# Gelu and Relu applied twice by ScalarE, in another order of the steps

**Profiler page.** How to read it: one execution, slowest core, us unless ns; L and a number is a source line. 1 busy time by engine, 2 the same in 40 slices (tenths; PEclk the granted TensorE clock), 3 DMA queues, 4 the chain that set the end, 5 groups by cost and what they waited for, 6 DMA issues and landing times. The chain is left out here.

```text
span 372.1 us, 7497 instructions; the slowest of 8 cores (367.6 to 372.1 us)
## 1 busy us (share of the span) xinstructions
PE 330.2 (89%) x2766; PEld 293.8 (79%) x2766; DVE 245.6 (66%) x705; ACT 206.4 (55%) x532; POOL 153.6 (41%) x184
## 2 busy tenths in 40 slices
...
PEclk9969999999996899999989999998999999999997
...
DMA packets 7764, 13.34 MB, mean 36 GB/s; under 512 B 816, under 2 KB 3888, under 8 KB 7600
## 3 DMA queue, kind: packets, MB, share of 16 engines
...
## 5 line engine op out<-in xcount | busy, mean ns | idle before, releaser
L809 ACT ACTIVATE S<-S,nmax 128x256 f32<-128x256 f32 x128 | 63.6, 499 | 12.8 <-DVE nmax L1071 12.7
L615 POOL TENSOR_TENSOR rstd<-rstd,power 128x2 f32<-128x2 f32 x20 | 16.0, 798 | 104.3 <-DVE rstd L1016 104.1
L1071 DVE CUSTOM_DVE_ANT_0 S<-bank,nb 128x256 f32<-128x256 f32 x128 | 47.4, 418 | 13.8 <-PE bank L1395 13.6
L779 ACT ACTIVATE PT<-bank 128x512 f32<-128x512 f32 x66 | 39.1, 592 | 26.8 <-PE bank L1408 18.1
L1408 PE MATMUL bank<-ident,S 128*128 128x128 f32 x256 | 43.3, 294 | 9.8 <-ACT PT L779 9.5
L1255 PE MATMUL bank<-tTh,WH 128*128 128x256 f32 x176 | 46.4, 295 | 2.5 <-ACT tTh L779 2.4
L1113 DVE TENSOR_TENSOR hl<-hf,hh 128x512 fp32r<-128x512 f32 x31 | 25.0, 810 | 32.2 <-POOL hh L672 32.2
L1257 PE MATMUL bank<-tTh,WL 128*128 128x256 f32 x176 | 45.0, 287 | 0.0
L1408 PEld LDWEIGHTS bank<-ident,S 128*128 128x128 f32 x256 | 30.2, 148 | 17.1 <-ACT PT L779 14.1
L672 POOL TENSOR_SCALAR hh<-hf 128x512 fp32r<-128x512 f32 x31 | 20.7, 668 | 55.0 <-PE bank L1262 20.7
L1255 PEld LDWEIGHTS bank<-tTh,WH 128*128 128x128 f32 x176 | 34.1, 194 | 4.4 <-ACT tTh L779 3.8
...
## 6 DMA issues: line engine op xcount, KB each, us to landing
...
```

The costliest lines, as they stand in the source:

```text
L615: e.tensor_tensor(rstd[:, s, :], rstd[:, s, :], power[:, :], ALU.pow).then_inc(rstd_ok, 1)
L779: e.activation(dst, src, ACT.Copy).then_inc(done, 1)
L809: e.activation(S[:, h % SLOTS, r, :], S[:, h % SLOTS, r, :], ACT.Exp, bias=nmax[:, h % SLOTS, r:r + 1], scale=-1.0, accum_out=rsum[:, r, h ...
L1071: e.tensor_tensor_reduce(S[:, h % SLOTS, r, :], halved(h % 2)[:, r, :], nbias[s][a][:, r, :], 1.0, 3.3e38, ALU.add, ALU.min, nmax[:, h % S ...
```

**Old kernel.**

| | before |
|---|---|
| median of 3 runs | 373.83 us |
| the profiled execution | 373.84 us, its slowest core's span 372.1 us |
| spans of the 8 cores | 367.6 to 372.1 us |
| mean granted TensorE clock of the cores | 0.961 to 0.977 |
| VectorE busy | 245.6 us (66%) |
| ScalarE busy | 206.4 us (55%) |
| GpSimd busy | 153.6 us (41%) |

**Computes.**

```python
# layer 0: pre-norm attention with 8 heads, then an MLP
x1 = residual + (out @ wo + bo)
n2 = _ln(x1, ln2_g, ln2_b)
mlp = jax.nn.gelu(n2 @ w1 + b1, approximate=False) @ w2 + b2      # 256 -> 1024 -> 256
x  = x1 + mlp
# layer 1: attention with 8 heads, add, norm.  layer 2: attention with one head, add, norm
# layer 3: per edge label (4 of them) a mean over neighbours, then a GRU cell, then a norm
agg = jnp.einsum('dbmn,bnh->bmdh', weight, hid).reshape(..., D * H)
out = jax.nn.relu(_linear(agg, Wd, bd))
r = jax.nn.sigmoid(_linear(out, Wri, bri) + _linear(hid, Wrh, brh))
z = jax.nn.sigmoid(_linear(out, Wzi, bzi) + _linear(hid, Wzh, bzh))
n = jnp.tanh(_linear(out, Wni, bni) + r * _linear(hid, Wnh, bnh))
```

**Modification.** ScalarE applies Gelu twice to the same bank, first into the high half (rounded by the write) and then in full into hf; Relu likewise. GpSimd's parts of `up` and `relu` go. VectorE's `up_low` and `relu_low` wait for both results, TensorE's `down` and `gates_out` for the two high activations. The wait for the buffer's last reader (`down` two quarters before) moves from GpSimd to ScalarE. STEPS is replaced by another order of the same steps, shown here at its start. Waits for the split weights go by their place in the list, and VectorE's wait for the mask stands before heads 0 and 1.

```diff
 STEPS = [
-    ("load_x", 0, 0), ("load_ln",), ("stats", 0, "in"), ("first", "q0"), ("centre", 0, "in"), ("norm", 0, "in"),
-    ("load_adj", 0, 0), ("prep_copy", 0), ("first_low", "q0"), ("first_low", "k0"), ("load_cols",),
-    ("load_first", "q0"), ("load_first", "k0"), ("first", "k0"), ("turn", 0, "in"), ("gains",), ("turn_low", 0, "in"),
-    ("load_x", 1, 0), ("load_adj", 1, 0), ("load_first", "v0"), ("prep_bias", 0), ("warm", 22), ("prep_edge", 0),
...
+    ("load_x", 0, 0), ("load_ln",), ("first", "q0"), ("stats", 0, "in"), ("load_first", "q0"), ("load_first", "k0"),
+    ("load_adj", 0, 0), ("load_cols",), ("load_first", "v0"), ("centre", 0, "in"), ("norm", 0, "in"), ("turn", 0, "in"),
+    ("load_x", 1, 0), ("prep_copy", 0), ("first", "k0"), ("first_low", "q0"), ("gains",), ("turn_low", 0, "in"),
+    ("first_low", "k0"), ("prep_bias", 0), ("stats", 1, "in"), ("centre", 1, "in"), ("warm", 22), ("first_low", "v0"),
...
 ]

The rest of the diff:

```diff
@@ -671,15 +670,6 @@
                 e.tensor_scalar(half_hi(t)[:, slot, :], half_f(t)[:, slot, :], 1.0, 0.0, ALU.mult, ALU.add).then_inc(done, 1)
-            def up(s, j):
-
-                if j >= 2:
-
-                    after(down_mm, ("down", s, j - 2))
-
-                wait(up_act, "up", 2, alone=True)
-                high(j % 2, up_hi)
-
             def hidden(s):
@@ -694,12 +684,6 @@
                 wait(agg_ok, "agg", alone=True)
                 high(d % 2, agg_hi)
-
-            def relu(s):
-
-
-                wait(relu_ok, "relu", 2, alone=True)
-                high(0, relu_hi)
             def gates(s):
@@ -730,7 +714,7 @@
                 e.tensor_tensor(mix, mix, n, ALU.add).then_inc(mixed, 1)
             walk(e, t, {"split": split, "prep_copy": prep_copy, "prep_bias": prep_bias, "prep_mask": prep_mask,
-                        "stats": stats, "residual": residual, "up": up, "hidden": hidden, "agg": agg, "relu": relu,
+                        "stats": stats, "residual": residual, "hidden": hidden, "agg": agg,
                         "gates": gates, "cand": cand})
@@ -824,7 +808,12 @@
                 wait(up_mm, "up")
                 if j >= 2:
+                    after(down_mm, ("down", s, j - 2))
+
                     after(up_lo, ("up_low", s, j - 2))
+                for f in range(2):
+                    e.activation(half_hi(t)[:, j % 2, f * D:f * D + D], halved(bk(t, 6 + j % 2))[:, f, :], ACT.Gelu,
+                                 bias=col("b1", 2 * j + f)).then_inc(up_hi, 1)
                 for f in range(2):
                     e.activation(half_f(t)[:, j % 2, f * D:f * D + D], halved(bk(t, 6 + j % 2))[:, f, :], ACT.Gelu,
                                  bias=col("b1", 2 * j + f)).then_inc(up_act, 1)
@@ -871,6 +860,8 @@
                 wait(wd_mm, "wd")
+                for m in range(DC):
+                    e.activation(half_hi(t)[:, 0, m * D:m * D + D], halved(bk(t, 4))[:, m, :], ACT.Relu, bias=col("bd", m)).then_inc(relu_hi, 1)
                 for m in range(DC):
                     e.activation(half_f(t)[:, 0, m * D:m * D + D], halved(bk(t, 4))[:, m, :], ACT.Relu, bias=col("bd", m)).then_inc(relu_ok, 1)
@@ -1063,7 +1054,7 @@
                 if h >= SLOTS:
                     after(turn_p_mm, ("turn_p", s, a, h - SLOTS))
-                if h == 0:
+                if h < 2:
                     masked()
                 after(score_mm, ("pair", s, a, h // 2))
@@ -1101,7 +1092,10 @@
                     wait(stored[s], ("store", s), 16)
-                e.wait_ge(split_lo, WIDE["w1"] // DC)
+                if t.turn == 0:
+
+                    after(split_lo, ("split", "w1", 2))
+                    after(split_lo, ("split", "w1", 3))
                 wait(proj_mm, "proj")
@@ -1115,7 +1109,8 @@
             def up_low(s, j):
-                after(up_hi, ("up", s, j))
+                after(up_hi, ("up", s, j), 2)
+                after(up_act, ("up", s, j), 2)
                 low(j % 2, up_lo)
             def agg_low(s, d):
@@ -1198,7 +1193,8 @@
             def relu_low(s):
-                wait(relu_hi, "relu")
+                wait(relu_hi, "relu", 2)
+                wait(relu_ok, "relu", 2)
                 low(0, relu_lo)
             def gates(s):
@@ -1299,7 +1295,9 @@
                         elif name in ("qk2", "vo2"):
                             e.wait_ge(fold2_lo, ("qk2", "vo2").index(name) + 1)
                         else:
-                            e.wait_ge(split_lo, SPLITS.index(name if name in SPLITS else (name, 0)) + 1)
+                            one = name if name in SPLITS else (name, 0)
+
+                            after(split_lo, ("split", *one))
             def warm(n):
```

More of the change, by code:

```diff
@@ L84 @@
[L84 to L138, removed]
@@ L144 @@
-    ("qk", 1, 0), ("qk_low", 1, 0), ("v", 1, 0), ("pair", 1, 0, 0), ("store", 0), ("cand", 1), ("prep_zero", 1),
-    ("score", 1, 0, 1), ("score", 1, 0, 0), ("proj", 0, "o0"), ("stats", 0, "mid"), ("pair", 1, 0, 1),
-    ("turn_p", 1, 0, 0), ("score", 1, 0, 3), ("centre", 0, "mid"), ("turn_p", 1, 0, 1), ("turn_back", 1),
-    ("score", 1, 0, 2), ("norm", 0, "mid"), ("turn_p", 1, 0, 3), ("stats", 1, "fin"), ("turn", 0, "norm"),
-    ("pair", 1, 0, 2), ("centre", 1, "fin"), ("turn_p", 1, 0, 2), ("turn_low", 0, "norm"), ("up", 0, 0), ("up", 0, 1),
@@ L149 @@
-    ("residual", 0, "mid"), ("up", 0, 2), ("up_low", 0, 0), ("down", 0, 0), ("pv", 1, 0, 3), ("score", 1, 0, 5),
-    ("score", 1, 0, 4), ("pair", 1, 0, 3), ("turn_p", 1, 0, 5), ("up", 0, 3), ("prep_zero", 0), ("norm", 1, "fin"),
-    ("residual", 1, "in"), ("turn_p", 1, 0, 4), ("up_low", 0, 1), ("down", 0, 1), ("score", 1, 0, 6), ("up_low", 0, 2),
-    ("down", 0, 2), ("down", 0, 3), ("up_low", 0, 3), ("score", 1, 0, 7), ("turn_p", 1, 0, 6), ("mlp_sum", 0),
-    ("recip", 1, 0), ("turn", 0, "sum"), ("turn_low", 0, "sum"), ("turn_p", 1, 0, 7), ("recip_turn", 1, 0),
@@ L159 @@
-    ("up_low", 1, 0), ("score", 0, 1, 4), ("up_low", 1, 1), ("down", 1, 0), ("keeps", 0), ("residual", 1, "mid"),
-    ("down", 1, 1), ("down", 1, 2), ("up_low", 1, 2), ("up_low", 1, 3), ("down", 1, 3), ("score", 0, 1, 5),
-    ("turn_p", 0, 1, 4), ("mlp_sum", 1), ("keeps", 1), ("pv", 0, 1, 3), ("pair", 0, 1, 3), ("turn", 1, "sum"),
-    ("score", 0, 1, 6), ("score", 0, 1, 7), ("turn_p", 0, 1, 5), ("residual", 0, "x2"), ("turn_low", 1, "sum"),
-    ("qk", 1, 1), ("turn_p", 0, 1, 6), ("recip", 0, 1), ("recip_turn", 0, 1), ("turn_p", 0, 1, 7), ("qk_low", 1, 1),
@@ L164 @@
-    ("pair", 1, 1, 0), ("score", 1, 1, 1), ("v", 1, 1), ("pv", 0, 1, 7), ("score", 1, 1, 0), ("pair", 1, 1, 1),
-    ("heads", 0, 1), ("residual", 1, "x2"), ("turn_p", 1, 1, 0), ("score", 1, 1, 3), ("heads_low", 0, 1),
-    ("score", 1, 1, 2), ("proj", 0, "o1"), ("stats", 0, "l1"), ("turn_p", 1, 1, 1), ("pair", 1, 1, 2),
-    ("turn_p", 1, 1, 2), ("turn_p", 1, 1, 3), ("centre", 0, "l1"), ("norm", 0, "l1"), ("turn", 0, "l1"),
-    ("score", 1, 1, 4), ("pv", 1, 1, 3), ("score", 1, 1, 5), ("turn_low", 0, "l1"), ("pair", 1, 1, 3),
@@ L174 @@
-    ("spread", 0, 1), ("spread", 0, 0), ("centre", 0, "l2"), ("norm", 0, "l2"), ("a2", 1), ("hidden", 0),
-    ("turn", 0, "l2"), ("turn_low", 0, "l2"), ("masks", 1), ("score2", 1), ("agg", 0, 0), ("agg_low", 0, 0),
-    ("residual", 1, "l1"), ("gates_hid", 0, "r"), ("agg", 0, 1), ("turn_p2", 1), ("count", 1), ("count_low", 1),
-    ("agg", 0, 2), ("agg_low", 0, 1), ("z2", 1), ("wd", 0, 0), ("turn", 1, "z2"), ("spread", 1, 1),
-    ("turn_low", 1, "z2"), ("agg_low", 0, 2), ("agg", 0, 3), ("proj", 1, "vo2"), ("wd", 0, 1), ("wd", 0, 2),
@@ L179 @@
-    ("agg_low", 0, 3), ("stats", 1, "l2"), ("spread", 1, 0), ("wd", 0, 3), ("relu", 0), ("gates_hid", 0, "zn"),
-    ("centre", 1, "l2"), ("norm", 1, "l2"), ("hidden", 1), ("relu_low", 0), ("turn", 1, "l2"), ("agg", 1, 1),
-    ("agg", 1, 0), ("turn_low", 1, "l2"), ("gates_out", 0), ("wd", 1, 0), ("agg_low", 1, 1), ("agg_low", 1, 0),
-    ("gates", 0), ("agg", 1, 2), ("agg", 1, 3), ("cand", 0), ("wd", 1, 1), ("wd", 1, 2), ("gates_hid", 1, "zn"),
-    ("wd", 1, 3), ("relu", 1), ("agg_low", 1, 2), ("turn_back", 0), ("agg_low", 1, 3), ("stats", 0, "fin"),
@@ new lines @@
+    ("first_low", "k0"), ("prep_bias", 0), ("stats", 1, "in"), ("centre", 1, "in"), ("warm", 22), ("first_low", "v0"),
+    ("prep_edge", 0), ("first", "v0"), ("prep_mask", 0), ("split", "w1", 2), ("qk", 0, 0), ("qk_low", 0, 0),
+    ("second",), ("pair", 0, 0, 0), ("score", 0, 0, 1), ("score", 0, 0, 0), ("v", 0, 0), ("norm", 1, "in"),
+    ("pair", 0, 0, 1), ("turn_p", 0, 0, 0), ("score", 0, 0, 2), ("turn_p", 0, 0, 1), ("score", 0, 0, 3),
+    ("load_adj", 1, 0), ("pair", 0, 0, 2), ("load_second",), ("turn_p", 0, 0, 2), ("split", "w1", 1), ("turn", 1, "in"),
@@ new lines @@
+    ("split", "w1", 0), ("load_ring",), ("turn_p", 0, 0, 3), ("score", 0, 0, 4), ("score", 0, 0, 5), ("pair", 0, 0, 3),
+    ("prep_copy", 1), ("score", 0, 0, 6), ("pv", 0, 0, 3), ("prep_bias", 1), ("score", 0, 0, 7), ("turn_low", 1, "in"),
```

(78 more changed lines are left out.)

38 lines of the change are left out of this document (19 added, 19 removed).

**Outcome.** Change in run time: +3.2%.

The changed kernel takes 387.98 us (median of 6 runs, 383.27 to 394.29) against 373.41 us before, 1.0317 times the time (95% interval 1.0252 to 1.0381): slower by 3.2%. Medians here hold every run; ratios and intervals leave out those in which the cores of one die ran at a visibly lower clock, so a median can stand above its ratio (the changed kernel's other three runs took 383.27 to 386.68 us).

A forecast was written before the change was run, and what follows sets the result against it. TensorE was taken to bound the kernel, busy 330.2 us, 89% of the span. Sum: 373.8 + 1.5 (ScalarE's added work) - 1 (start) - 3 (middle) = 371.3 us, range 365 to 379.

The forecast's parts named there:

- No wait names the high halves, so removing GpSimd's pass gains nothing on TensorE: MLP and Relu slices: dropping 20 GpSimd passes, about 12 us, gains TensorE near zero, as the old order covered their latency.
- ScalarE's added work costs 1 to 2 us: TensorE's 16 waits for PT from ScalarE: 19 us of added activations might add 1 to 2 us; 1.5 in the sum.
- ScalarE goes to about 225 us: ScalarE's busy time: 40 added activations of 0.474 us, 19 us, take it from 206 to about 225 us.
- The start gains 1 us: Start: q0 and k0 load ahead of adj and cols, transposed rows are evicted before k0 is rounded; about 1 us less.
- The new order saves 3 us in the middle, by judgement: Middle: some 20 us of waits and the clock dips are open to a better order; put at 3 us less.
- The end keeps its chain: End of the kernel: its chain stays as it was, with no term in the sum.
- The way to a slower time that I named, at 384 us: Doubled activations ahead of PT and tTh copies nearly double 9.5 and 3.4 us waits, more clock dips; slower by over 1%: 0.21.

The follow-up runs named there:

- the two moves: Changed kernel with the old start, graph 1's second-round bias add behind its normalisation, and head 7's transposition (graph 0) ahead of the spreads: 1.0425 times before.

**Why the prediction was wrong.**

I forecast 371.3 us (365 to 379). Measured were 387.98 us and a ratio of 1.0317.

The main cause: the new order is dearer than the old one, above all outside the MLP, where the doubled Gelu does not stand (only four doubled Relus do). At like clock the changed kernel is 7.9 us longer on a core (367.6 to 375.5 us), and of 9.1 us of added hold-up of TensorE 5.7 lie in attention and the layer changes, 1.6 in the start and only 1.8 in the MLP stages. The new order with GpSimd's rounding kept lost more there still (about 62 us of hold-up, after 53.5) and took 396.24 us, so the order is enough for it without the doubled form. In the old order the doubled form added 3.7 us there; how much of the 5.7 is its own is not separated. The slowest core adds about 3 us by a lower clock, and part of that is the program's too: in the new start five of eight cores fell to half clock at TensorE's wait for a low half of the weights, in the old start none.

The doubled form has a price of its own, which the new order mostly hides. It moves the wait for the down products of two slices earlier into ScalarE's queue, where the exponentials and the PT copies (the transposed probabilities) of the other graph stand behind it, and adds 40 activations there. In the old order that costs some 20 us (393.02 us, ratio 1.0567); in the new order a third buffer that takes the wait away leaves the hold-up as it is (70.2 us, after 70.6).

- "No wait names the high halves, so removing GpSimd's pass gains nothing on TensorE": this stands. The kernel before has no TensorE wait for them. GpSimd's busy time fell by 16.8 us (forecast: about 12) and nothing followed from it.
- "ScalarE's added work costs 1 to 2 us": this step failed, in two ways. The added activations alone, in an unused buffer and in the old order, cost 4.7 us at like clock (ratio 1.0141). And the sum had no term for the moved wait, though the diff shows it: that line alone, in the old order, gave 382.42 us against 372.0, 8.4 to 8.7 us at like clock. With the doubled form in the old order ScalarE stood still for 12.5 us in four gaps. GpSimd had the same wait before, and no TensorE wait for its result came of it.
- "ScalarE goes to about 225 us": it went to 216.6. In the old order the 40 activations took it from 206.4 to 220.3 us, 0.35 us each and not 0.474, since neighbours overlap (0.84 us for two); the new order has 11 table loads of 1.283 us and not 13, which takes off 2.6 us more.
- "The start gains 1 us": wrong in sign. q0 and k0 come earlier, but the cast and bias of adj on GpSimd come later and then run beside VectorE's small preparations, which took longer, and a low half of the weights stands behind those in VectorE's queue. First scores begin at 18.9 us and no more at 17.0; with the old start back, at 17.3, and the kernel is 1.4 us shorter at like clock.
- "The new order saves 3 us in the middle, by judgement": wrong in sign too, and the step that failed most. It cost 5.7 us of hold-up outside start and MLP, and the new order with GpSimd's rounding took 396.24 us (ratio 1.0618). A new order was read as free to improve; it was bound to the new form.
- "The end keeps its chain": this stands. The wait for res_y near the end was 3.9 us and is 4.0.
- The way to a slower time that I named, at 384 us, had TensorE's waits for PT nearly doubled. They fell from 9.5 to 6.6 us. That its number lies near the measured one is luck: the queue behind ScalarE was the right place for the doubled form in the old order (there as waits for exponentials, 5.9 us), but it is not what the changed kernel pays.

Partly settled: which steps of the new order hold the 5.7 us. Its longest gaps outside the MLP stages are the same with the doubled form and with GpSimd's rounding: TensorE is held up 2.6 us ahead of the normed rows of the second graph's layer 2 (first round), 2.0 us ahead of the normed rows of the last MLP, 1.6 us ahead of the layer-2 probabilities (hf) and 1.4 us ahead of a transposition of xin, which holds layer 3's reciprocal counts there, all in the second half of the span. In the kernel before the last three are 0.9, 0.9 and 1.0 us and the first does not stand out (under 0.8). These four make 4 to 5 of the 5.7 us. That they cause the loss was not tried: the two moves made against the first two shortened one by 0.9 us, lengthened the other by 0.7 and gained nothing.

The Trainium skill, "Perfetto Trace Analysis", section Tensor Engine Instruction (MATMUL, LD_WEIGHTS), says that ScalarE's execution queue is strictly first in, first out. The traces agree: with the doubled form in the old order, no exponential overtook the Gelu that was held, in gaps of up to 4.0 us.
